# Attention of a routed block: where the maximum is subtracted, where Exp reads, and where the division is done

## The diff under test

- `sm` has 8 buffers, `pr` is gone. VectorE (even units) and GpSimd (odd units) subtract the minimum in place in `sm`, ahead of the transposes.
- TensorE transposes the differences; ScalarE does Exp straight from PSUM into `prT`, for every unit; no engine copies probabilities, and Exp sums no rows.
- `v_cur` holds ones in the 16 columns beside each head's 16 values, so that the product with the values gives the row sums too. All 32 products of a chunk are made in one piece, each turn in a bank of its own.
- Each turn's result is copied to SBUF, turned to token-major, divided there (reciprocal of a ones column, one multiplication), and each pair of turns is turned back into `onT`.
- Scores run up to 6 units ahead instead of 4, still in 4 banks. GpSimd's products for the kept rows come ahead of the gathers of mask columns, and its splitting of `w2` is spread between subtractions. `wo` is loaded in one transfer.

```diff
-AHEAD = 4
+AHEAD = 6
+RING = 4
+SM_RING = 8
-LAG = 7
+LAG = 5
...
-        sm = [arena2[:, n * K:(n + 1) * K] for n in range(4)]
-        pr = [arena2[:, 2048 + n * K:2048 + (n + 1) * K] for n in range(4)]
+        sm = [arena2[:, n * K:(n + 1) * K] for n in range(SM_RING)]
...
-                pool.memset(v[:, :, :, :], 0.0).then_inc(zeroed, 1)
+                pool.memset(v[:, :, :, :], 1.0).then_inc(zeroed, 1)
...
+            def below(b, hg, u):                                  # GpSimd, odd units
+                pool.wait_ge(sm_ready, n + 1)
+                pool.tensor_scalar(sm[n % SM_RING][:, 0:K - 1], sm[n % SM_RING][:, 0:K - 1], nmax[:, c, h:h + 1], None,
+                                   ALU.subtract).then_inc(below_ready[1], 1)
...
-                def turn_probs(hg, u):
-                    pe.wait_ge(pr_ready, n + 1)
-                        pe.wait_ge(prT_copied[u % 2], (b * TURNS + hg) * (UNITS // 2) + u // 2)
-                        mm = pe.transpose(ps[:, 2 + u % 2, k * P:(k + 1) * P], pr[u % 4][:, k * P:(k + 1) * P],
+                def turn_scores(hg, u):
+                    pe.wait_ge(below_ready[u % 2], n // 2 + 1)
+                        pe.wait_ge(prT_ready, n - 1)
+                        mm = pe.transpose(ps[:, 2 + u % 2, k * P:(k + 1) * P],
+                                          sm[n % SM_RING][:, k * P:(k + 1) * P], ident[:, :])
...
-                    for k in range(half * C // 2, (half + 1) * C // 2):
+                    for k in range(C):
+                        nk = P - (k == C - 1)
                         for h in range(HG):
-                            mm = pe.matmul(ps[h * HP:(h + 1) * HP, 4, c * P:(c + 1) * P],
-                                           v_cur[hg % 2][:, k, h, :], prT[c % 2][:, h, k, :],
-                                           start=(c == 0 and k == 0 and hg % 2 == 0),
-                                           stop=(c == C - 1 and k == C - 1 and hg % 2 == 1))
+                            mm = pe.matmul(ps[h * HP:(h + 1) * HP, o_bank(hg, c), c * P:(c + 1) * P],
+                                           v_cur[hg % 2][0:nk, k, h, :], prT[c % 2][0:nk, h, k, :],
+                                           start=(k == 0), stop=(k == C - 1))
...
+                def turn_heads(hg, cs):
+                    pe.wait_ge(oT_ready, heads_number(b, hg, cs) + 1)
+                    for c in cs:
+                        mm = pe.transpose(ps[:, o_bank(hg, c), c * P:(c + 1) * P], oT[:, c * P:(c + 1) * P], ident[:, :])
+                    mm.then_inc(o_done, 1)
+                def turn_pair(p, cs):
+                    pe.wait_ge(on_ready, heads_number(b, 2 * p + 1, cs) + 1)
+                    for c in cs:
+                        mm = pe.transpose(ps[:, pair_bank(p, c), c * P:(c + 1) * P], on_tok[:, p, c, :],
...
-                    act.activation(pr[u % 4][:, 0:K - 1], sm[u % 4][:, 0:K - 1], ACT.Exp,
-                                   bias=nmax[:, c, h:h + 1], scale=-1.0,
-                                   accum_out=rsum[:, c, h:h + 1]).then_inc(pr_ready, 1)
+                    act.wait_ge(belowT_done, n + 1)
+                    act.activation(prT[c % 2][:, h, :, :], ps[:, 2 + u % 2, :].rearrange("p (k n) -> p k n", k=C),
+                                   ACT.Exp, scale=-1.0).then_inc(prT_ready, 1)
...
-                    dve.reciprocal(rinv[:, c, :], rsum[:, c, :]).then_inc(rinv_ready, 1)
-                    dve.tensor_copy(rinv_w[:, c, :, half:half + HD], rinv[:, c, :]...).then_inc(rinv_ready, 1)
+                def below(hg, u):                                 # VectorE, even units
+                    dve.tensor_scalar(sm[n % SM_RING][:, 0:K - 1], sm[n % SM_RING][:, 0:K - 1], nmax[:, c, h:h + 1], None,
+                                      ALU.subtract).then_inc(below_ready[0], 1)
+                def normalise_heads(hg, cs):
+                    dve.wait_ge(o_done, heads_number(b, hg, cs) + 1)
+                    step.link(dve.reciprocal(rinv[:, n, :, :], o[:, :, :, HD:HD + 1]))
+                    dve.tensor_tensor(on_tok[:, hg // 2, n, half:half + HG * HD]...,
+                                      o[:, :, :, 0:HD], rinv[:, n, :, :].broadcast_to((P, len(cs), HG, HD)),
+                                      ALU.mult).then_inc(on_ready, 1)
```

More of the change, by code:

```diff
@@ L408, in all_turns, with heads_number, pair_number, o_bank @@
                 body(hg)
[L410 to L423, removed]
+        O_STEPS, PAIR_STEPS = TURNS + 1, PAIRS + 1
+        def heads_number(b, hg, cs):
+            return b * O_STEPS + hg + (cs[0] > 0)
+        def pair_number(b, p, cs):
+            return b * PAIR_STEPS + p + (cs[0] > 0)
+        def o_bank(hg, c):
+            return 4 if hg == TURNS - 1 and c >= 2 else 4 + hg % 2
+        def pair_bank(p, c):
+            return o_bank(2 * p + 1, c)
         block = ctx.enter_context(nc.Block())
@@ L446, in _ @@
                 sp.dma_start(ln_col[:, 1, :], ln2.rearrange("(k p) -> p k", p=P)).then_inc(w2_loaded, 16)
[L447 to L451, removed]
+            sp.dma_start(wo_sb[:, :, :], wo.rearrange("(k p) n -> p k n", p=P)).then_inc(w2_loaded, 16)
             for G in range(NGB):
@@ L620, in gather_mask_rows, with split_w2 @@
                     gather(m_rows[b][:, c, :], mask_rows, row_m[:, b, c:c + 1], m_rows_in[b])
[L622 to L625, removed]
+            def split_w2(n):
+                f = n % FB
+                if n == 0:
+                    pool.wait_ge(sm_ready, TURNS * UNITS)
+                    pool.wait_ge(w2_done, C)
+                if n < FB:
                     pool.tensor_copy(w2_hi[:, f, :], w2_sb[:, f, :]).then_inc(ffn_w_ready, 1)
-                for f in range(FB):
-                    pool.wait_ge(ffn_w_ready, KD + FB + f)
+                else:
+                    pool.wait_ge(ffn_w_ready, KD + FB)
                     pool.tensor_tensor(w2_lo[:, f, :], w2_sb[:, f, :], w2_hi[:, f, :].bitcast(F32),
@@ L649, in _ @@
             for b in range(B):
+                kept(b)
+            for b in range(B):
                 pool.wait_ge(rows_ready[b], 3)
                 gather_mask_columns(b)
-            for b in range(B):
[L653 to L657, removed]
-                pool.wait_ge(v_ready[b], C)
[L660 to L675, removed]
@@ new lines, in _, with values_of @@
+            pool.wait_ge(nm_done[0], C)
+            pool.memset(arena2[:, 0:SM_RING * K].rearrange("p (n k) -> p n k", n=SM_RING)[:, :, K - 1:K],
+                        0.0).then_inc(zeroed, 1)
+            pool.wait_ge(zeroed, 3)
+            def values_of(b, hg):
+                turn = hg + b * TURNS
+                if turn >= 2:
+                    pool.wait_ge(pv_done, (turn - 1) * C)
+                pool.tensor_copy(v_cur[hg % 2][:, :, :, 0:HD], v_sb[b][:, :, bass.ts(hg, HG * HD)].rearrange(
+                    "p c (h w) -> p c h w", h=HG)).then_inc(v_cur_ready, 1)
@@ new lines, in below @@
+            def below(b, hg, u):
+                c, h = units[u]
+                n = unit_number(b, hg, u)
+                pool.wait_ge(sm_ready, n + 1)
+                pool.tensor_scalar(sm[n % SM_RING][:, 0:K - 1], sm[n % SM_RING][:, 0:K - 1], nmax[:, c, h:h + 1], None,
+                                   ALU.subtract).then_inc(below_ready[1], 1)
+            for b in range(B):
+                pool.wait_ge(v_ready[b], C)
+                for hg in range(2):
+                    values_of(b, hg)
+                for hg in range(TURNS):
+                    for u in range(1, UNITS, 2):
+                        below(b, hg, u)
+                        if u == 9 and 0 < hg < TURNS - 1:
+                            values_of(b, hg + 1)
+                        if b == B - 1 and hg in (1, 2):
+                            split_w2((hg - 1) * FB + u // 2)
@@ new lines, in turn_scores, with values @@
+                    mm.then_inc(belowT_done, 1)
+                def values(hg, c):
+                    turn = hg + b * TURNS
+                    pe.wait_ge(prT_ready, unit_number(b, hg, 0) + HG * (c + 1))
+                    if c == 0:
+                        if turn == 0:
+                            pe.wait_ge(qk_ready[1], C)
+                        pe.wait_ge(v_cur_ready, turn + 1)
+                        if hg >= 2:
+                            pe.wait_ge(on_ready, heads_number(b, hg - 2, (0,)) + 1)
+                        if hg == TURNS - 1:
+                            pe.wait_ge(onT_ready, pair_number(b, 0, (0,)) + 1)
+                    if hg == TURNS - 1 and c == 2:
+                        pe.wait_ge(on_ready, heads_number(b, hg - 1, (0,)) + 1)
+                    for k in range(C):
+                        nk = P - (k == C - 1)
+                        for h in range(HG):
+                            mm = pe.matmul(ps[h * HP:(h + 1) * HP, o_bank(hg, c), c * P:(c + 1) * P],
+                                           v_cur[hg % 2][0:nk, k, h, :], prT[c % 2][0:nk, h, k, :],
```

(108 more changed lines are left out.)

90 lines of the change are left out of this document (27 added, 63 removed).

## The program it belongs to

```python
# first half: a linear recurrence with gate over x (2 x 4096 x 256), residual, layernorm (not touched)
# second half, per batch: k = 512, the kc = 511 tokens with the largest router weights
x_sel, m_sel = x[bidx, sel_idx], m[...sel_idx..., ...sel_idx...]
q, kk, v = rope(heads(hn @ wq)), rope(heads(hn @ wk)), heads(hn @ wv)      # 16 heads of 16
sc = q @ kk^T / sqrt(16) + m_sel
a  = softmax(sc, axis=-1)
o  = (a @ v) @ wo
x1 = x_sel + o
x2 = x1 + gelu(rmsnorm(x1, ln2) @ w1) @ w2
```

## The kernel as it stood

| | before |
|---|---|
| time, median of 3 | 481.47 us |
| span of the profiled execution | 479.4 us |
| its busy time: PE / DVE / ACT / POOL | 443.7 / 396.5 / 287.3 / 182.1 us |
| first and last score product starts | 255.4 and 432.2 us |
| mean of one: mask and minimum (DVE) | 683 ns |
| mean of one: Exp with row sum (ACT), and the readout of the sum | 719 and 192 ns |
| mean of one: copy of turned probabilities, DVE / ACT | 688 / 579 ns |
| busy in 285 to 295 us: PE / DVE / ACT / POOL | 10.00 / 9.65 / 9.44 / 0.00 us |
| granted TensorE clock there | 1.00 |

### One profiled run, no edit

How to read it: one execution, slowest core, us unless ns; L and a number is a source line. 1 busy time by engine, 2 the same in 40 slices (tenths; PEclk the granted TensorE clock), 3 DMA queues, 4 the chain that set the end, 5 groups by cost and what they waited for, 6 DMA issues and landing times.

```text
span 479.4 us, 10265 instructions
## 1 busy us (share of the span) xinstructions
PE 443.7 (93%) x3525; PEld 328.7 (69%) x3525; DVE 396.5 (83%) x1227; ACT 287.3 (60%) x617; POOL 182.1 (38%) x231
## 2 busy tenths in 40 slices
PE   8798999999999987999997999998998999999893
PEld 5687888777777742476774666676796666666592
DVE  4778898788998799868789999997966999995673
ACT  4436555565546527024768999985435999995640
POOL 8356667775677742076045000002001500000374
PEclk9899999999999999998999999999999999999998
DMA  8713342234321211046872000000000000000011
GB/s 246 253 45 91 120 142 91 88 94 135 124 89 46 79 53 45 1 131 217 332 213 76 1 3 2 1 3 1 1 1 0 3 1 2 3 2 1 0 40 50
DMA packets 29370, 33.89 MB, mean 71 GB/s; under 512 B 5860, under 2 KB 24968, under 8 KB 29320
## 3 DMA queue, kind: packets, MB, share of 16 engines
q1 hardware_dynamic: 23088, 24.78, 16.0%
q0 software_dynamic: 3520, 8.40, 5.7%
q10 hardware_dynamic: 2712, 0.06, 0.3%
HBM read 19.59 MB, written 13.63 MB: 69 GB/s over the span
## 4 chain that ended last, share of the span: by engine, by line
PE 50%; DVE 6%; POOL 5%; ACT 5%; issue 4%; POOLq 0%; DVEq 0%; ACTq 0%
PE ps L1011 12%; PE ps L1028 8%; PE ps L995 6%; PE ps L1080 3%; PE ps L1115 3%; PE ps L928 3%; PE ps L698 3%; PE ps L960 2%; PE ps L832 2%; POOL arena L519 2%; PE ps L885 1%; PE ps L1086 1%; ACT arena L1350 1%; PE ps L933 1%; PE ps L1106 1%
## 5 line engine op out<-in xcount | busy, mean ns | idle before, releaser
L1350 ACT ACTIVATE arena<-arena,nmax 128x511 f32<-128x511 f32 x128 | 91.6, 719 | 3.2 <-DVE nmax L1827 3.0
L1827 DVE CUSTOM_DVE_ANT_0 arena<-ps,nmask 128x511 f32<-128x511 f32 x128 | 84.8, 683 | 0.6 <-issue 0.6
L1011 PE MATMUL ps<-ident,arena 128*128 128x128 f32 x512 | 78.7, 276 | 4.1 <-ACT big L422 2.3
L1011 PEld LDWEIGHTS ps<-ident,arena 128*128 128x128 f32 x512 | 58.7, 140 | 25.9 <-ACT arena L1350 15.7
L731 PE MATMUL ps<-wgd_hi,x_hi 128*128 128x512 f32 x128 | 51.6, 403 | 0.0
L733 PE MATMUL ps<-wgd_hi,x_lo 128*128 128x512 f32 x128 | 50.5, 395 | 0.0
L732 PE MATMUL ps<-wgd_lo,x_hi 128*128 128x512 f32 x128 | 50.4, 393 | 0.0
L995 PE MATMUL ps<-arena 96*128 96x512 bf16 x128 | 48.4, 384 | 0.8 <-DVE x_sel L1892 0.5
L422 DVE COPY big<-ps 128x512 f32<-128x512 f32 x64 | 44.0, 688 | 5.4 <-PE ps L1011 4.1
L519 POOL TENSOR_TENSOR arena<-arena 128x512 f32<-128x512 f32 x30 | 38.8, 1293 | 9.6 <-DVE arena L1471 7.9
L422 ACT COPY big<-ps 128x512 f32<-128x512 f32 x64 | 37.0, 578 | 8.0 <-PE ps L1028 6.2
(11 more groups left out here) (267 smaller groups left out, 1033.1 us busy)
## 6 DMA issues: line engine op xcount, KB each, us to landing
arena<-in_L_attn_x SPq DMA_DIRECT2D x16, 512.0 KB, 4.6
out<-ob_sb SPq DMA_DIRECT2D x16, 512.0 KB, 3.2
w_sb<-in_L_ffn_w SPq DMA_DIRECT2D x2, 1024.0 KB, 10.3
mt_scratch<-nmask SPq DMA_DIRECT2D x8, 256.0 KB, 5.8
mt_scratch<-big SPq DMA_DIRECT2D x8, 256.0 KB
big<-in_L_attn_Wg SPq DMA_DIRECT2D x1, 256.0 KB, 4.2
big<-in_L_attn_WD SPq DMA_DIRECT2D x1, 256.0 KB, 5.2
wqk<-in_L_ffn_wq SPq DMA_DIRECT2D x1, 256.0 KB, 7.8
```

The costliest lines, as they stand in the source:

```text
L1011: mm = pe.transpose(ps[:, 2 + u % 2, k * P:(k + 1) * P], pr[u % 4][:, k * P:(k + 1) * P], ident[:, :])
L1350: act.activation(pr[u % 4][:, 0:K - 1], sm[u % 4][:, 0:K - 1], ACT.Exp, bias=nmax[:, c, h:h + 1], scale=-1.0, accum_out=rsum[:, c, h:h + 1 ...
L1827: dve.tensor_tensor_reduce(sm[u % 4][:, 0:K - 1], ps[:, S_BANKS[b][u % AHEAD], 0:K - 1], nmask[b][:, c, 0:K - 1], 1.0, 3.4e38, ALU.add, AL ...
```

## A guess before measuring

VectorE, ScalarE and TensorE were taken to be at their limit together, with TensorE setting the pace afterwards. 128 x 0.04 = 5 us, half a microsecond from the ramp and a level tail gave 481.5 - 5.5 = 476.0 us, range 471.5 to 481.5.

## Measured

The edit hardly moved the run time (-0.44%).

The changed kernel took 479.51 us (median of 6 runs); its time is 0.9956 of the time before, 95% interval 0.9934 to 0.9977. By that ratio it is 2.1 us faster, where 5.5 us were forecast. Every ratio in this document compares with runs of the kernel before that were made beside it, here 6 with a median of 481.86 us. The profiled executions, which the rest goes by, differ by 1.9 us (479.4 and 477.5 us of span).

The account below looks back on a forecast made before the run.

Parts of the forecast that it names:

- GpSimd's load: GpSimd's subtractions of every second unit: 511 columns take 0.9 to 1.1 us, within the 2 us that two units last.
- The steady pace: TensorE in the steady stretch sets about 0.98 to 0.99 us a unit, from 1.026; 5 us gained over 128 units.
- the added transposes: Token-major division on TensorE: four more transposes a turn, about 0.45 us, 0.11 a chunk, taking 3.75 to 3.86 us.
- the jitter that was allowed for: TensorE's steady pace: near 0.97 us a unit by its work, about 0.98 to 0.99 with some jitter.
- The end of each batch: Tail of a batch: one wait for copies traded against two more transposes, coming out level.
- The start of a batch: Ramp of each batch, where Exp was late: may give half a microsecond.
- The other side: Longer loop or GpSimd's subtractions at 1.3 us: TensorE waits 0.06 us more a unit than saved; near 485 us; slower 0.15.
- the longer loop: Maximum, subtraction on another engine, transpose, Exp in series: could make TensorE wait 0.06 us more a unit than it saves.

## Review

### Why the prediction was right in direction and wrong in size

**What made the outcome.** The change gained where it was meant to, in TensorE's pace, and gave most of it back elsewhere. Between the first and the 61st of the 64 units of a batch, 3.6 us were gained in batch 0, and with the splitting of `w2` alone moved behind the subtractions as much in batch 1 (58.65 us for 62.24). The main loss is GpSimd's: 2.4 us of it in batch 1, where it had more work than the pace allows. The ends of the two batches cost 1.9 us and the start of batch 1 another 0.9 us. Most of the gain is one changeover of TensorE saved in each chunk: with the products of a chunk put back into two pieces alone, the kernel took 484.65 us, 1.0055 of the time before. What is left of all this is the 1.9 us between the two profiled executions (2.1 by the ratio). The table sets it beside the forecast, in us gained:

| | forecast | measured |
|---|---|---|
| pace over 60 units, without the waits for GpSimd | +5 | +7.1 |
| waits for GpSimd in batch 1 | 0 | -2.4 |
| starts of the batches | +0.5 | -0.9 |
| ends of the batches | 0 | -1.9 |

The first two rows together are 4.7 us gained. That it looks like the 5 us forecast is luck: a gain that was put too low and a loss that was not counted nearly cancel.

**The step that failed first: GpSimd's load.** Its subtractions were taken as 0.9 to 1.1 us, from an operation over 256 columns that took 552 ns, and so as staying within the 2 us that two units last. They took 1.705 us in the mean. Alone they would still have fitted (batch 0 ran at 3.84 us a chunk), but the same engine had to split `w2` between them in batch 1, which the prediction did not add: 0.73 us more, 2.25 to 2.44 us for two units against 1.92 of TensorE's pace. Chunks 10 to 12 took 2.44 us longer than in batch 0, and TensorE waited up to 1.11 us for one subtraction. With that splitting alone moved behind the subtractions, the kernel took 477.18 us, 0.990 of the time before, against 0.9956 with it in place: 2.5 to 2.7 us came back.

**What makes the subtraction slow.** With VectorE's own subtraction left out, GpSimd's median fell from 1734 to 1574 ns; with 512 columns for 511 it stayed at 1722 ns. So 0.16 us are the neighbour's and the odd width costs nothing. Why 511 columns take 1.57 us and 256 took 0.55 stays open: the subtraction works in place, and the other does not and multiplies twice. Nor was 552 ns a fixed size. In the changed kernel the same operation over 256 columns stands some 25 us earlier, beside other work, and takes from 553 to 1482 ns (shortest, median, longest):

```profile
L638 POOL TENSOR_SCALAR ob_sb<-x_sel,wf_sel,keep_m x8: 553/968/1482, 226.7 to 233.8; 128x256 f32<-128x256 f32 x8
```

The Trainium skill (SBUF — State Buffer, "Who interferes with whom") says that a `tensor_scalar` of VectorE can run in a mode that takes the ports it shares with GpSimd, that whichever of the two engines issues first then holds them for its whole instruction, and that the other fully blocks meanwhile. The trace agrees that they interfere, but not that one waits for the other's end. VectorE's subtraction took 0.48 us where it began 0.18 us ahead of GpSimd's, and GpSimd's then took 1.75 us. It took 0.58 us where it began 0.3 us before one of GpSimd's ended, and 0.92 us where it began 0.04 us into one of 1.56 us, so that it ended 0.6 us ahead of it. The delays in the spans are thus 0.1 to 0.44 us for VectorE and 0.16 us for GpSimd. The Trainium skill (GPSIMD Engine Reference, "3.1 Elementwise — side-by-side cycle accounting") gives 769 ns for a best-case loop over 512 elements. No subtraction here came nearer than 1560 ns.

**The steady pace: forecast right, its base read wrong.** The forecast was 0.98 to 0.99 us a unit. Sixty units took 58.67 us in batch 0, 0.978 each. The sum gave 3.75 us for a chunk without the added transposes, which took 3.84; the jitter that was allowed for covered it. Two pieces of products a chunk against one were put at 0.25 us; with the two pieces put back alone the plain chunk (one without transposes of a finished turn's result) rose from 3.84 to 4.08 us, and the kernel took 484.65 us, 1.0055 of the time before. So 72% of the pace's gain in batch 0 is the changeover saved; what made the rest was not separated. The gain was larger than forecast, 3.57 us for 60 units, since the kernel before did not run at 1.026 us a unit. That figure was 40 us divided by the 39 mask passes of the stretch from 275 to 315 us, of which the first began at 274.85 and the last ended behind 315; their starts are 1.053 us apart, and over 60 units the mean is 1.037. Nor did TensorE's starts lie as close there as its own work let them, as the prediction had it. It computed 4.00 us a chunk, and the plain chunks took 4.17. The loads for transposes waited 2.7 us for Exp in those 40 us (the number behind L1350 in this row of the kernel before):

```profile
L1011 PEld LDWEIGHTS ps<-ident,arena 128*128 128x128 f32 x152 | 17.6, 140 | 6.2 <-ACT arena L1350 2.7 <-issue 1.7
```

TensorE doesn't run free after the change either. It still stops for 0.26 and 0.17 us a chunk, and the transposes start 0.1 us after the Exp that empties their bank. Two banks between transposes and Exp thus seem to be the next limit; a third was not tried. VectorE is not: with its subtraction left out the plain chunk stayed at 3.84 us.

**The end of each batch: forecast level, lost 1.4 and 0.5 us.** The step that failed is that the tail trades one wait for copies against two more transposes. The token-major division puts two turns, a reciprocal, a multiplication and a second copy between the last products and the last output projection, in series over three engines. With that left out for the last two chunks alone, the stretch from unit 60 to the first copy of the next batch's mask fell from 12.41 to 10.41 us, below the 11.03 us of the kernel before. The prediction counted the added transposes by TensorE's time (0.45 us a turn) and not by the handovers: 0.86 and 0.70 us of idle loads, where the kernel before had one of 0.71.

**The start of a batch: forecast to gain 0.5 us, lost 0.9 us in batch 1.** There the first transposes come 2.53 us after the first mask pass, before 1.59. TensorE issues in order, and the fifth and later scores wait for mask passes, since there are four banks. With scores 4 units ahead alone the lead was 1.75 us, but the kernel took 482.16 us, 1.0012 of the time before: the distance pays for itself later. In batch 0 the first transposes came at the same time as before: the wait behind the first mask pass grew by 0.3 us (2.23 to 2.54), and that pass came 0.3 us earlier.

**The other side.** The prediction named, as the way to a slower kernel, GpSimd's subtraction slowed beside VectorE, or the longer loop. GpSimd was what acted, but in 3 of 32 chunks rather than in all, and mostly by its own 1.57 us and the splitting of `w2`; the neighbour's share was 0.16 us an operation.

### What to carry to other kernels

An engine that gets work because it was idle must be charged with everything it still has to do in that stretch, in the worst turn and not in the mean; here three chunks of 32 lost 2.44 us, where 5.5 us was the whole forecast gain. Size an operation on it from a row of the same operation, width and neighbours, or time it by itself first. And when an operation is made one piece to save changeovers, look at the ends of the loop as well: a chain of handovers that hides in the middle is paid in full there. When a pace is read from a count in a window, go from the first start to the last, since a window's ends cut through operations: here that moved it from 1.026 to 1.053 us.

### What the runs showed of the hardware

- GpSimd's `tensor_scalar` over 128x511 float32, in place with one pointer operand, took 1562 to 1595 ns with VectorE's subtraction left out, 1564 to 1842 with it. VectorE takes 474 ns at best for the same operation and 921 at worst; its mask passes of that width, which read PSUM, take 668 to 693.
- How long VectorE's subtraction took depended on when it began within one of GpSimd's: 0.92 us at 0.04 us into it, 0.87 at 0.09, 0.76 at 0.20, 0.61 at 0.35, and 0.48 at 0.56. In the first four it ended 0.96 us after GpSimd's had begun, each time.
- Going from products on the whole array to products on groups of 32 columns and back left TensorE's loads idle for 0.17 and 0.20 us, whatever the number of products between (16 or 32).
- In the profiled executions TensorE's granted clock fell to the lower of its two levels (1.2 and 2.4 GHz) for a few us in some places, and not in the same ones from one execution to the next. The start of the first mask pass goes with it. Where the clock was 1.00 from 15 to 25 and from 210 to 225 us, the pass started at 254.15 us (division left out) and 254.36 us (scores 4 units ahead). Where it was 0.89 in the second of these stretches alone, it started at 255.63 us (changed kernel) and 255.64 us (splitting moved). Where it was 0.83 in the first too, it started between 255.85 and 257.24 us (four kernels, that before among them, at 255.92). So a difference of spans of 1.5 us between two kernels can lie outside what was changed, which is why marks were compared here; within the last group the clock does not tell all of it.
